# The residual and skip term x + D xn: made by TensorE with a diagonal of D instead of by GpSimd

### Which function is being tuned?

```python
xn = layernorm(x)                       # per token
x_dbl = xn @ x_proj_w.T                 # 128 rank columns, 16 of B, 16 of C
delta = softplus(rank @ dt_proj_w.T + dt_proj_b)
h = exp(delta * A) * h + delta * xn * B # along the tokens, 512 channels x 16 states, A = -exp(A_log)
x1 = x + (h @ C) + D * xn               # D * xn and x are the part that the change is about
x2 = layernorm(x1)
# 8 experts, 2 chosen per token by the router; per expert 512 -> 2 x 512 (gate, up) -> 512
out = x1 + sum_of_2(weight * scale[e] * (gelu(x2 @ w_gate[e]) * (x2 @ w_up[e])) @ w_down[e])
```

### Which lines change?

TensorE makes x + D xn for a block of 128 tokens in one bank: the identity times `x_in` (512 columns), and then for each block of 128 channels `u` (xn transposed, which is there for the projections) times a diagonal of D, added into its 128 columns. ScalarE copies the bank to `x1`. TensorE does the four blocks of a chunk at steps 56 to 59, ScalarE copies them one step later. GpSimd's four products with `d_row` and four sums per chunk are gone, and so are `d_row`, its making at the start and two semaphores. `room` takes 4.2 passes off each of the steps 56 to 59; as the plan is scaled to eight tiles a chunk, the other steps take a little more. `x_in` and `xn` are free for the next chunk once TensorE's blocks are done.

```diff
-        d_row = sb("d_row", [P, DM])
+        d_diag = sb("d_diag", [P, KB, P])
...
-        PE_Z, AC_Z, GP_DELTA, GP_BASE = 47, 48, 57, 42
+        PE_Z, AC_Z, GP_DELTA, PE_BASE, AC_BASE = 47, 48, 57, 56, 57
...
-            passes -= 2 * (s in range(PE_Z, PE_Z + 2 * KB, 2)) + 1 * (s == PE_CT) + 1 * (s == at["pe_lg"])
+            passes -= 2 * (s in range(PE_Z, PE_Z + 2 * KB, 2)) + 1 * (s == PE_CT) + 1 * (s == at["pe_lg"]) + 4.2 * (s - PE_BASE in range(TB))
             return max(0.8, passes)
...
-            def skip(c, t):
-
-                if t == 0:
-                    gp.wait_ge(S["xn_ready"], (c + 1) * TB)
-                    taken_away(gp, "d")
-                    if c >= 2:
-                        gp.wait_ge(S["x1_stored"], c * 16)
-                        gp.wait_ge(S["x2_ready"], (c - 1) * TB)
-                gp.tensor_tensor(x1[:, c % 2, t], xn[:, t], d_row[:], ALU.mult).then_inc(S["base_half"], 1)
-
-            def residual(c, t):
-                gp.wait_ge(S["base_half"], c * TB + (t + 1))
-                gp.tensor_tensor(x1[:, c % 2, t], x1[:, c % 2, t], x_in[:, t], ALU.add).then_inc(S["base_ready"], 1)
...
-            for t in range(TB):
-                skip(0, t)
-                residual(0, t)
...
-                    if s in range(GP_BASE, GP_BASE + 2 * TB, 2):
-                        skip(c, (s - GP_BASE) // 2)
-                    if s in range(GP_BASE + 1, GP_BASE + 1 + 2 * TB, 2):
-                        residual(c, (s - GP_BASE - 1) // 2)
...
+            def copy_base(c, t):
+
+                full(ac, "base", c, t)
+                if t == 0 and c >= 2:
+                    ac.wait_ge(S["x1_stored"], c * 16)
+                    ac.wait_ge(S["x2_ready"], (c - 1) * TB)
+                nc.scalar.copy(x1[:, c % 2, t], ring_bank("base", c, t)[:]).then_inc(free("base", c, t), 1)
...
-            full(ac, "d")
-            nc.scalar.copy(d_row[:], ring_bank("d")[:]).then_inc(free("d"), 1)
...
+                if st - 1 in range(TB):
+                    copy_base(0, st - 1)
...
+                    if s - AC_BASE in range(TB):
+                        copy_base(c, s - AC_BASE)
...
-                    dv.wait_ge(S["base_ready"], c * TB + (t + 1))
+                    taken_away(dv, "base", c, t)
...
-                V.tensor_scalar(h[:, 0, 0, k * P:(k + 1) * P], ident[:], d_skip[:, k:k + 1], None, ALU.mult).then_inc(S["d_diag"], 1)
+                V.tensor_scalar(d_diag[:, k], ident[:], d_skip[:, k:k + 1], None, ALU.mult).then_inc(S["d_diag"], 1)
...
+            def base(c, t):
+                to = begin("base", c, t)
+                nc.tensor.matmul(to[:], ident[:], x_in[:, t], start=True, stop=False)
+                for k in range(KB):
+                    last = nc.tensor.matmul(to[:, k * P:(k + 1) * P], u[:, k, t * P:(t + 1) * P], d_diag[:, k], start=False,
+                                            stop=k == KB - 1)
+                ended(last, "base", c, t)
...
+            for t in range(TB):
+                base(0, t)
...
+                    if s - PE_BASE in range(TB):
+                        base(c, s - PE_BASE)
```

More of the change, by code:

```diff
@@ L162, in selective_scan_moe_kernel @@
             "var_eps_ready var2_eps_ready rstd_ready rstd2_ready stats_ready stats2_ready mean_sq_ready "
-            "rms_ready xn_ready base_half base_ready z_ready exp_z_ready softplus_ready delta_ready du_ready "
+            "rms_ready xn_ready z_ready exp_z_ready softplus_ready delta_ready du_ready "
             "da_ready dbu_ready scan_done state_saved hT_full acc_done scaled sums_done x1_stored x2_ready "
@@ L326, in take_turn @@
             rounds[b] += 1
-        head = [("d",)] + [("u", 0, k) for k in range(KB)] + [("rk", 0), ("cb", 0), ("ct", 0)] + [("z", 0, k) for k in range(KB)]
+        head = ([("u", 0, k) for k in range(KB)] + [("rk", 0), ("cb", 0), ("ct", 0)] + [("z", 0, k) for k in range(KB)]
+                + [("base", 0, t) for t in range(TB)])
         for i, what in enumerate(head):
@@ L350, in selective_scan_moe_kernel @@
                         take_turn(st, st - s + AC_U + 2 * k, "u", c, k)
+                if s - PE_BASE in range(TB):
+                    take_turn(st, st + AC_BASE - PE_BASE, "base", c, s - PE_BASE)
                 for what, first, last in (("rk", PE_RK, AC_RK), ("cb", PE_CB, AC_CB), ("ct", PE_CT, AC_CT)):
@@ L409, in load_x @@
             def load_x(c):
-                wait(sp, "base_ready", c * TB)
+                if c >= 1:
+                    for t in range(TB):
+                        taken_away(sp, "base", c - 1, t)
                 sp.dma_start(x_in[:], x[c * CH:(c + 1) * CH, :].rearrange("(b p) d -> p b d", p=P))\
@@ L665, in norm_x @@
                     ac.wait_ge(S["stats_ready"], c + 1)
-                    wait(ac, "base_ready", c * TB)
+                    if c >= 1:
+                        full(ac, "base", c - 1, TB - 1)
                 nc.scalar.activation(xn[:, t], x_in[:, t], ACT.Identity, bias=nmr[:, 0, t:t + 1],
@@ L1169, in _ @@
             pe.wait_ge(S["consts"], CONSTS)
[L1170 to L1174, removed]
             for k in range(KB):
@@ L1183, in _ @@
                 time_rank(0, k)
+            pe.wait_ge(S["d_diag"], KB)
+            for t in range(TB):
+                base(0, t)
             pe.wait_ge(S["wr_ready"], KB)
```

### Where does the old version spend its time?

One profiled execution on the slowest core, in us unless ns is written; L12 is line 12 of the kernel. 1 busy time (PEld: TensorE's weight loads), 2 busy tenths in 40 slices (PEclk: granted clock), 3 DMA queues, 4 the chain that ended last, 5 costly groups with the idle time before them and its releaser, 6 DMA issues. The chain is left out here.

```text
span 1500.6 us, 24913 instructions
## 1 busy us (share of the span) xinstructions
PE 1309.3 (87%) x8196; PEld 977.0 (65%) x8196; DVE 1069.5 (71%) x1547; ACT 865.6 (58%) x1354; POOL 1025.1 (68%) x912
## 2 busy tenths in 40 slices
PE   4587787548989998999899989998979999999996
PEld 2344343326767776777677777676767777888874
DVE  1898996998998999999899989998999300000000
ACT  4577676535766586658665756576555433434432
POOL 5999979969876898689868976898683421111111
PEclk9799899657999999999999999999999999999998
DMA  4112221324696868786968687769786899999994
GB/s 116 43 35 69 73 79 36 93 100 167 198 318 187 276 226 288 241 261 226 325 207 257 226 284 249 257 226 308 226 284 205 288 359 352 337 333 336 332 333 125
DMA packets 152481, 333.26 MB, mean 222 GB/s; under 512 B 31328, under 2 KB 31840, under 8 KB 152352
## 3 DMA queue, kind: packets, MB, share of 16 engines
q1 hardware_dynamic: 136288, 293.57, 57.2%
q0 software_dynamic: 16064, 38.09, 10.9%
HBM read 284.62 MB, written 47.00 MB: 221 GB/s over the span
## 5 line engine op out<-in xcount | busy, mean ns | idle before, releaser
L558 POOL TENSOR_TENSOR dbu<-du,brep 128x512 f32<-128x512 f32 x512 | 674.3, 1437 | 89.8 <-DVE h L867 83.8
L867 DVE TENSOR_TENSOR_SCAN h<-bank,state,dbu 128x512 f32<-128x512 f32 x512 | 648.3, 1274 | 63.4 <-POOL dbu L558 32.1
L1153 PEld LDWEIGHTS bank<-xT,w_gu 128*128 128x128 f32 x4544 | 533.0, 192 | 48.1 <-issue 48.1
L718 ACT ACTIVATE bank<-delta,a_neg 128x512 f32<-128x512 f32 x512 | 352.4, 690 | 358.0 <-DVE h L867 355.9
L1153 PE MATMUL bank<-xT,w_gu 128*128 128x128 f32 x4544 | 549.1, 276 | 0.0
L1089 PE MATMUL bank<-ident,h 128*128 128x128 f32 x2048 | 336.8, 291 | 114.8 <-DVE x L881 83.4
L1089 PEld LDWEIGHTS bank<-ident,h 128*128 128x128 f32 x2048 | 249.7, 149 | 274.1 <-DVE x L881 103.6
L881 DVE SCALAR_TENSOR_TENSOR x<-bank,ct,x 128x512 f32<-128x512 f32 x452 | 329.3, 729 | 33.8 <-PE bank L1089 33.5
L587 POOL DMA_INDIRECT out<-ysb,aux x71 | 112.3, 1582 | 287.0 <-ACT ysb L779 223.7
L976 DVE TENSOR_TENSOR act<-act,bank 128x512 f32<-128x512 f32 x71 | 48.6, 684 | 285.5 <-PE bank L1153 285.5
L1165 PE MATMUL bank<-w_down,act 128*128 128x512 f32 x432 | 218.6, 622 | 24.2 <-issue 22.6
(11 more groups left out here) (131 smaller groups left out, 915.8 us busy)
## 6 DMA issues: line engine op xcount, KB each, us to landing
w_gu<-expert_weights SPq DMA_DIRECT2D x71, 2048.0 KB, 9.3
w_down<-expert_weights SPq DMA_DIRECT2D x54, 1024.0 KB
brep<-b_rows SPq DMA_DIRECT2D x128, 256.0 KB, 5.3
xt<-sorted_rows SPq DMA_DIRECT2D x71, 256.0 KB, 6.9
delta<-expert_weights SPq DMA_DIRECT2D x17, 1024.0 KB, 9.5
x_in<-x SPq DMA_DIRECT2D x8, 1024.0 KB, 8.1
out<-x SPq DMA_DIRECT2D x8, 1024.0 KB, 11.4
aux<-sorted_rows SPq DMA_DIRECT2D x142, 0.5 KB, 5.7
```

The source lines that it names most:

```text
L558: gp.tensor_tensor(dbu[:, st % BR], du[:, c % 2, k], brep[:, m % BRR], ALU.mult).then_inc(S["dbu_ready"], 1)
L718: nc.scalar.activation(da[st % DAR][:], delta[:, c % 2, k], ACT.Exp, scale=a_neg[:, k, n:n + 1])\
L867: V.tensor_tensor_scan(h[:, m % HG, k], da[st % DAR][:], dbu[:, st % BR], state[:, n, k:k + 1], ALU.mult, ALU.add).then_inc(S["scan_done"], 1)
L1153: last = nc.tensor.matmul(ring_bank(what, g)[:, j * P:(j + 1) * P], w_gu[:, g % 2, k, half * H + j * P:half * H + (j + 1) * P], xT[:, g % ...
```

### How fast was the old version?

| | value |
|---|---|
| median of 3 runs | 1504.26 us |
| the profiled execution's own time | 1502.63 us |
| its span | 1500.6 us |
| PE, DVE, ACT, POOL busy over the span | 87%, 71%, 58%, 68% |
| 200 to 400 us: PE, DVE, POOL busy; granted clock | 142.92, 180.64, 172.79 us; 0.79 |
| 600 to 800 us: PE, DVE, POOL busy; granted clock | 189.36, 185.02, 160.47 us; 0.99 |
| 1200 to 1500 us: PE, DVE, POOL busy; granted clock | 284.50, 17.93, 48.06 us; 0.98 |
| first and last start of a scan on DVE (512 of them) | 41.8 and 1153.8 us |
| GpSimd's product x + x_in, 128x512, x32 | 47.3 us busy, 1478 ns mean |

### What was expected?

TensorE, carrying expert tiles beside the scan from step 36 of the third chunk, was taken to bound the kernel. Terms of 22 + 2 - 7 = 17 us slower gave 1521 us, 8 times in 10 between 1504 and 1536.

### Faster or slower?

The edit cost 0.72% of the run time.

The changed kernel takes 1513.72 us (median of 4 runs, 1512.87 to 1515.59), the kernel before 1503.86 us beside it: ratio 1.0072, 95% interval 1.0053 to 1.0091, that is 9.9 us slower. The profiled execution has a span of 1512.4 us, 11.8 us more than the one of before.

What follows compares the result with a forecast made beforehand.

Steps and rivals of the forecast that it cites:

- The sum of 17 us: Whole kernel: 22 us over five chunks plus 2 us in the tail minus 7 us, so 17 us slower.
- A base block costs 1.75 us of TensorE: Each block's two records of 512 columns and eight of 128 take 0.86 + 0.89 = 1.75 us, 7 us a chunk.
- About 3 us a chunk are lost at the base steps: Steps 56 to 59: 6 passes, 2.6 us of TensorE, against 1.83 us of VectorE, losing about 3 us a chunk.
- Pieces of expert tiles moved to the other steps: Steps outside 56 to 59: moved pieces fill them by 3% more, for another 1 to 2 us a chunk.
- Together 22 us over five chunks: Chunks with expert tiles beside the scan: 4.5 us lost in each of five, 22 us.
- 2 us for a quarter of a tile that slips into the tail: Behind the scan: a quarter of a tile slips into the tail, costing some 2 us.
- Relief of GpSimd gives back the 5.8 us: First chunks: taking work off GpSimd gives back the 5.8 us that the scan waited for it.
- TensorE has room in the first chunks: First chunks: TensorE has room there; no size was given for this alone.
- The start gains 1 us: Start of the kernel: a gain of about 1 us.
- The strongest way to the other side: Slack takes all of the added 7 us, only early relief counts: 1498 us; faster by over 0.2% had chance 0.13.
- 8 us of slack a chunk: In the rival, slack of 8 us a chunk takes the added 7 us, as the plan moves pieces out of base steps.
- the prediction's own 92%: Between 400 and 1000 us: TensorE's counted products come to 552 us at the granted 0.98, 92% of the stretch.

### Why was the prediction right, and where its terms were wrong?

The forecast was slower, 1521 us with a range of 1504 to 1536, and the kernel took 1513.72 us (1503.86 us before, ratio 1.0072). The main cause is the one named: TensorE is the engine that the end waits for from the first expert tile on (step 36 of the third of the eight chunks), and the change gives it 7.0 us more a chunk, while what it takes off GpSimd mattered in one chunk only. With the D products alone left out, half of the added TensorE time, the kernel took 1498.18 us (ratio 0.9977): about 14 us less than the changed kernel, more than the whole loss of 9.9 us. In the fourth to seventh chunk the 28 us of added work split in two: TensorE's idle time fell by 14.1 us, and the stretch grew by 13.8 us against the old kernel with the same new plan of tile pieces. The sum of 17 us, however, had two terms badly sized. (Below, a base block is x + D xn for 128 tokens on TensorE, the base steps are the four steps of a chunk that have one, 56 to 59, and a pass is one matmul of 512 columns in the profile, 0.43 us.)

- *A base block costs 1.75 us of TensorE.* Right: in the trace the products of x_in take 0.87 us and those of u with D 0.89 us.
- *About 3 us a chunk are lost at the base steps.* Near: against the old kernel with the new plan, the steps just behind the blocks are 1.55 + 0.51 = 2.1 us longer. TensorE had 3.87 us of idle time in those four steps, more than half of the added 7.0.
- *Pieces of expert tiles moved to the other steps fill them by 3% and cost another 1 to 2 us a chunk.* The plan gives the other steps 3.36 passes in place of 3.19, which is 5%. The cost is wrong in sign in the scan: the old kernel with only the new plan took 592.6 us for the fourth to seventh chunk in place of 597.8. What counts is not how full a step is on average, but where in the chunk a tile's down products meet weights that have not landed. The same 6.8 passes set back in the third chunk made those four chunks 32 us longer (638.4 in place of 606.4), with TensorE's waits at 41.5 us in place of 15.9, most of them in front of the down products.
- *Together 22 us over five chunks.* The term that was mis-sized. From the third to the eighth chunk the changed kernel loses 7.1 us against before. Against the old kernel with the new plan, which has the same pieces and no base blocks, the third to seventh lose 15.1 us.
- *2 us for a quarter of a tile that slips into the tail, behind the scan.* The shift is right, 6.8 passes or 2.9 us, and its price far too small: the stretch from the last scan start to the end grew by 11.7 us. In the old kernel that shift alone made it 8.9 us longer, and the total 1512.86 us against 1501.04. In the changed kernel the last routing meets a gelu and its table loads on ScalarE, TensorE waits 2.9 us, and the granted clock between 1140 and 1200 us is 0.91 in place of 1.00.
- *Relief of GpSimd gives back the 5.8 us that the scan waited for it.* Right: that wait is gone, the second chunk is 7.6 us shorter, and with eight products that nobody reads put on GpSimd in each of the first two chunks the wait is 5.8 us again and the total 1524.66 us (ratio 1.0160). That TensorE has room in the first chunks is not quite so: without the D products the first two took 3.4 us less.
- *The start gains 1 us.* It gained nothing: the first scan starts at 41.8 us in both. TensorE begins the transposes of xn 0.93 us earlier (15.06 in place of 15.99 us), but they take 3.38 us in place of 2.46.

Two errors thus cancelled, 15 us too much in the scan and 10 us too little behind it. The cause and the direction were foreseen, but that the sum came within 8 us is in good part luck. The tail is not a separate cause that could be mended: with 6.8 passes more placed in the last chunk alone the stretch behind the last scan start went back to 349.0 us, the scan grew by 6.9 us, and the kernel still took 1510.34 us (ratio 1.0054). The strongest way to the other side, that 8 us of slack a chunk take all of the added 7 us, would have given 1498 us. With half of the added work taken out the kernel took 1498.18 us, so the half that stayed hardly cost anything. The 8 us do not follow from the prediction's own 92%, which leaves 12 us of a chunk of 149; TensorE's idle time before the change, 10.64 us between 600 and 800 us, gives 7.9. The slip of this rival was to count all idle time as room: about half of it lies in front of the down products, in the old kernel with the new plan 14.6 of 30.0 us, and that part took up nothing.

What stays open is the exact share of the plan: with the plan alone the old kernel was 4.9 us slower by its medians, but its profiled execution, the fastest of eight, has a span only 0.5 us above that of before, which was taken on another chip. Also steps 8 to 11, averaged over the fourth to seventh chunk, are 1.6 us longer in the changed kernel than in the old one with the new plan (10.81 us in place of 9.25), and without the D products too (11.00), so it isn't their load; what it is was not isolated.

The page Perfetto Trace Analysis of the Trainium skill (Identifying the Most-Contended Engine) warns that the busy share of matmuls is no good measure of how near TensorE is to its limit. The trace agrees in this: before the change a product of 128 columns of an expert tile is shown with 276 ns, while 64 of them back to back take 7.14 us, 0.112 us each. The busy time itself needs care at its window. Between 1200 and 1500 us TensorE shows 284.50 us busy, 95%, the same as the 189.36 of 200 us in the scan. But TensorE runs out of work before 1500 us; up to 1480 us the row of the kernel before is

```profile
1200.00:1480.00 280.00, 276.94 (x1899) 227.78 (x1898) 17.23 (x25) 110.88 (x125) 44.97 (x31) 0.99 1.00 335
```

which is 99% where nothing else holds TensorE back, against 95% in the scan.

### What carries over to other kernels?

Before work goes to another engine, price it on the engine that gets it, in each stage, by the spacing of its instructions back to back, and count as room only the idle time that stands where the new work can go (here 14.5 of 30.0 us; what stood in front of the down products took up nothing); the work taken away is worth only what someone waited for it (here 5.8 us of 1025). Where a fixed plan mixes pieces of two jobs, moving a few pieces moves all later ones against their loads and against the last serial chain: measure the new plan alone, without the new work. A loss that shows in the tail can be work of the same full engine pushed there from the middle.

### What did the runs show of the hardware that was not expected?

A shift of 6.8 passes (2.9 us of TensorE work) moved the total by 12 to 30 us, with the same work in all: 1512.86 us against 1501.04 in the old kernel, 1542.33 us in the changed one, against an estimate of 1511.8 us for it beside that run (1501.04 x 1.0072).

After the 2.92 us wait behind the last scan, eight products of 512 columns took 5.29 us in the changed kernel (3.59 us without the wait in front), and the granted clock of 1180 to 1190 us was 0.84. In the old kernel with the new plan the same wait of 2.92 us was followed by eight products in 3.59 us, and the granted clock of 1170 to 1190 us stayed at 1.00, so the wait alone doesn't decide it.
